# A decoder layer in one kernel: expert tiles with a transposed first layer, copied weights, and all 71 tiles written out

### Which function is being tuned?

```python
x = x + attn(layernorm(x)); x = x + xattn(layernorm(x), ctx)   # attention, then a recurrence
def ffn(x, router_W, router_b, W1, b1, W2, b2):                # x = x + ffn(layernorm(x))
    probs = softmax(einsum('bsd,de->bse', x, router_W) + router_b)
    mask  = one_hot(argmax(probs), N_EXPERTS)                  # top 1 of 8
    gates = mask * probs
    h = relu(einsum('bsd,edf->besf', x, W1) + b1)              # 128 -> 512
    y = einsum('besf,efd->besd', h, W2) + b2                   # 512 -> 128
    return einsum('bse,besd->bsd', gates, y)
```

### Which lines change?

The first layer now has the weights as its stationary operand, in four chunks of 128 columns, and gives the hidden layer already transposed, so the four transposes of `hb` go. VectorE copies the expert's 128x512 block of `w1_sb` to `w1_e` two tiles ahead. The bias `b1` now lies along partitions (`b1T`, a 128x32 table in place of one of 128x4096), and bias and ReLU are one operation for each chunk: three chunks on ScalarE, the fourth on VectorE. `etab` holds the expert's number alone. There are 71 tiles in place of 72, and all are written out.

```diff
-NT = B * T // P + NE
+NT = B * T // P + NE - 1
...
-                        step(nc.vector.tensor_scalar(tex[:, :], tex[:, :], float(NE - 1), None, ALU.min))
-                        step(nc.vector.tensor_scalar(etab[:, 0, :], tex[:, :], float(FF), None, ALU.mult))
-                        step(nc.vector.tensor_scalar(etab[:, 1, :], tex[:, :], float(D), None, ALU.mult))
+                        step(nc.vector.tensor_scalar(etab[:, :], tex[:, :], float(NE - 1), None, ALU.min))
...
             def run_tiles(eng, step):
-                head = RING + 6
-                for j in range(head):
-                    step(j, j % RING)
-                body = (NT - 2 - head) // RING * RING
-                with eng.Fori(head, head + body - RING + 1, RING) as j:
-                    for k in range(RING):
-                        step(j + k, (head + k) % RING)
-                for j in range(head + body, NT + 1):
-                    step(j, j % RING)
+                for j in range(NT + 1):
+                    step(j, j % RING, j == 0)
+
+            def expert(eng, j):
+                return eng.value_load(etab[0:1, bass.ds(j, 1)], min_val=0, max_val=NE - 1)
...
-                    def hidden(j, u, col):
+                    def hidden(j, u):
                         pe.wait_ge(a_xt, j + 1)
-                        wait(pe, v_hb, j - 1)
-                        nc.tensor.matmul(psH[:, u, :], xgT[:, u, :], w1_sb[:, bass.ds(col, FF)],
-                                         start=True, stop=True).then_inc(p_h, 1)
-                    def turn_hidden(j, u):
-                        pe.wait_ge(v_hb, j + 1)
+                        pe.wait_ge(v_w1, j + 1)
                         wait(pe, a_ht, j - 1)
+                        wait(pe, v_ht, j - 1)
                         for c in range(FC):
-                            mm = nc.tensor.transpose(psHT[:, u, c * P:(c + 1) * P], hb[:, u, c * P:(c + 1) * P], ident[:, :])
-                        mm.then_inc(p_ht, 1)
-                    def output(j, u, col):
+                            h = psHa[:, u, c * P:(c + 1) * P] if c < FC - 1 else psHv[:, u, 0:P]
+                            mm = nc.tensor.matmul(h, w1_e[:, u, c * P:(c + 1) * P], xgT[:, u, :], start=True, stop=True)
+                            if c == FC - 2:
+                                mm.then_inc(p_ha, 1)
+                        mm.then_inc(p_hv, 1)
+                    def output(j, u, e):
                         pe.wait_ge(a_ht, j + 1)
+                        pe.wait_ge(v_ht, j + 1)
                         wait(pe, v_yb, j - 1)
                         for c in range(FC):
-                            mm = nc.tensor.matmul(psY[:, u, 0:P], hT[:, u, c, :], w2_sb[:, bass.ds(col + c * P, P)],
+                            mm = nc.tensor.matmul(psY[:, u, 0:P], hT[:, u, c, :], w2_sb[:, bass.ds(e * FF + c * P, P)],
                                                   start=(c == 0), stop=(c == FC - 1))
                         mm.then_inc(p_y, 1)
...
-                    def step(j, u8):
+                    def step(j, u8, fresh):
                         u = u8 % 2
-                        if tile(j + 1):
-                            next_col = first_column(j + 1)
-                        if tile(j - 1):
-                            before_col = first_column(j - 1)
                         if tile(j + 2):
                             turn(j + 2, (u8 + 2) % RING)
-                        if tile(j):
-                            turn_hidden(j, u)
                         if tile(j + 1):
-                            hidden(j + 1, 1 - u, next_col)
+                            hidden(j + 1, 1 - u)
                         if tile(j - 1):
-                            output(j - 1, 1 - u, before_col)
+                            output(j - 1, 1 - u, expert(pe, j - 1))
...
-                    def relu(j, u):
-                        act.wait_ge(p_ht, j + 1)
+                    def relu(j, u, e):
+                        act.wait_ge(p_ha, j + 1)
                         wait(act, p_y, j - 1)
-                        nc.scalar.activation(hT[:, u, :, :].rearrange("p c n -> p (c n)"), psHT[:, u, :],
-                                             ACT.Relu).then_inc(a_ht, 1)
+                        for c in range(FC - 1):
+                            ins = nc.scalar.activation(hT[:, u, c, :], psHa[:, u, c * P:(c + 1) * P], ACT.Relu,
+                                                       bias=b1_sb[:, bass.ds(e * FC + c, 1)])
+                        ins.then_inc(a_ht, 1)
...
-                    def add_b1(j, u):
-                        col = dve.value_load(etab[0:1, 0, bass.ds(j, 1)], min_val=0, max_val=(NE - 1) * FF)
-                        dve.wait_ge(p_h, j + 1)
-                        wait(dve, p_ht, j - 1)
-                        nc.vector.tensor_tensor(hb[:, u, :], psH[:, u, :], b1_sb[:, bass.ds(col, FF)], ALU.add).then_inc(v_hb, 1)
+                    def weights(j, u, e):
+                        wait(dve, p_hv, j - 1)
+                        nc.vector.tensor_copy(w1_e[:, u, :], w1_sb[:, bass.ds(e * FF, FF)]).then_inc(v_w1, 1)
+
+                    def relu(j, u, e):
+                        c = FC - 1
+                        dve.wait_ge(p_hv, j + 1)
+                        wait(dve, p_y, j - 1)
+                        nc.vector.tensor_scalar(hT[:, u, c, :], psHv[:, u, 0:P], b1_sb[:, bass.ds(e * FC + c, 1)], 0.0,
+                                                ALU.add, ALU.max).then_inc(v_ht, 1)
...
+                        if tile(j + 2):
+                            of[(k + 2) % RING] = expert(dve, j + 2)
+                            weights(j + 2, u, of[(k + 2) % RING])
                         if tile(j + 1):
-                            add_b1(j + 1, 1 - u)
+                            relu(j + 1, 1 - u, of[(k + 1) % RING])
                         if tile(j - 1):
-                            add_b2(j - 1, 1 - u)
+                            add_b2(j - 1, 1 - u, of[(k - 1) % RING])
                             finish(j - 1, (u8 + RING - 1) % RING)
```

More of the change, by code:

```diff
@@ L51, in decoder_kernel @@
 def decoder_kernel(nc, x, ctxT, wqT, wkT, wvT, wi0T, wh0T, bi0, bh0, wi1T, wh1T, bi1, bh1,
-                   xwq, woT, bo, rw, rb, w1, b1, w2, b2, out):
+                   xwq, woT, bo, rw, rb, w1, b1T, w2, b2, out):
     x1_dram = nc.dram_tensor("x1_scratch", [B, T, D], F32, kind="Internal").ap()
@@ L79, in decoder_kernel @@
         w2_sb = X[:, NE * FF:]
-        etab = sbp("etab", [P, 2, NT], I32)
+        etab = sbp("etab", [P, NT], I32)
         rtab = sbp("rtab", [P, NT], I32)
-        b1_sb = sbp("b1_sb", [P, NE * FF])
+        b1_sb = sbp("b1_sb", [P, NE * FC])
         s_const = sem("s_const")
@@ L961, in _ @@
                                    w2.rearrange("e (c p) n -> p e c n", p=P)).then_inc(d_w, 16)
-                    sync.dma_start(b1_sb[:, :], b1.rearrange("(a e) f -> a (e f)", a=1).broadcast_to([P, NE * FF])).then_inc(d_w, 16)
+                    sync.dma_start(b1_sb[:, :], b1T).then_inc(d_w, 16)
                     sync.wait_ge(g_c, 2 + 6 + 2 * NE)
@@ L1509, in decoder_kernel @@
             xgT = sb("xgT", [P, 2, P])
-            hb = sb("hb", [P, 2, FF])
+            w1_e = sb("w1_e", [P, 2, FF])
             hT = sb("hT", [P, 2, FC, P])
@@ L1515, in decoder_kernel @@
             psX = ps("psX5", [P, 2, 512])
-            psH = ps("psH", [P, 2, 512])
-            psHT = ps("psHT", [P, 2, 512])
+            psHa = ps("psHa", [P, 2, 512])
+            psHv = ps("psHv", [P, 2, 512])
             psY = ps("psY", [P, 2, 512])
@@ L1522, in decoder_kernel @@
             a_xt = sem("a_xt5")
-            p_h = sem("p_h")
-            v_hb = sem("v_hb")
-            p_ht = sem("p_ht")
+            v_w1 = sem("v_w1")
+            p_ha = sem("p_ha")
+            p_hv = sem("p_hv")
             a_ht = sem("a_ht")
+            v_ht = sem("v_ht")
             p_y = sem("p_y")
@@ L1534, in run_tiles @@
             def run_tiles(eng, step):
-                head = RING + 6
-                for j in range(head):
-                    step(j, j % RING)
-                body = (NT - 2 - head) // RING * RING
-                with eng.Fori(head, head + body - RING + 1, RING) as j:
-                    for k in range(RING):
-                        step(j + k, (head + k) % RING)
-                for j in range(head + body, NT + 1):
-                    step(j, j % RING)
+                for j in range(NT + 1):
+                    step(j, j % RING, j == 0)
+            def expert(eng, j):
+                return eng.value_load(etab[0:1, bass.ds(j, 1)], min_val=0, max_val=NE - 1)
             def tile(j):
-                return not isinstance(j, int) or 0 <= j < NT
+                return 0 <= j < NT
             with nc.Block() as block:
@@ L1557, in load, with step @@
                         sync.dma_start(xr[:, u, :], xs_dram[bass.ds(row, P), :]).then_inc(d_x[u], 16)
-                    def step(j, u):
```

(94 more changed lines are left out.)

### What does the profiler show before the change?

The page is one execution under the profiler, slowest core; times in us unless marked ns, Lnnn a source line. Parts: engine busy times, 40 slices in busy tenths (PEclk is TensorE's granted clock), DMA queues, the critical chain, the costliest instruction groups (busy, mean ns, idle before and its releaser), DMA issues. The chain is left out here.

```text
span 1651.8 us, 86284 instructions
## 1 busy us (share of the span) xinstructions
PE 1395.1 (84%) x34396; PEld 1215.9 (74%) x34397; DVE 1139.0 (69%) x4573; ACT 737.2 (45%) x2083; POOL 430.7 (26%) x1194
## 2 busy tenths in 40 slices
PE   1627777777558999999999999999999999499997
PEld 1426666666437998888888888888888889366665
DVE  5879888888674677666776666666676666545454
ACT  2427777777523444444444444444444444133332
POOL 0000000000010233333333333333333333323333
PEclk9759998999858999999999999999999999689999
DMA  7000000000144000000000000000000000122221
GB/s 242 1 1 1 0 0 0 0 0 0 43 118 132 13 18 16 14 14 11 14 14 13 14 14 14 14 14 11 14 14 13 14 15 16 45 85 76 72 72 42
DMA packets 42140, 50.64 MB, mean 31 GB/s; under 512 B 5674, under 2 KB 33836, under 8 KB 41800
## 3 DMA queue, kind: packets, MB, share of 16 engines
q1 hardware_dynamic: 35376, 34.98, 7.3%
q0 software_dynamic: 5376, 12.66, 2.2%
q10 hardware_dynamic: 1304, 1.86, 0.3%
HBM read 30.52 MB, written 19.48 MB: 30 GB/s over the span
## 5 line engine op out<-in xcount | busy, mean ns | idle before, releaser
L452 POOL TENSOR_TENSOR X<-X,yv 128x128 f32 (+1 forms) x64 | 29.4, 459 | 412.4 <-DVE yv L662 412.4
L1059 PE MATMUL sc_ab<-h_a,KH 128*128 128x48 f16 (+2 forms) x4096 | 124.5, 183 | 5.1 <-issue 2.2
L1059 PE MATMUL sc_ab<-h_b,KH 128*128 128x48 f16 (+2 forms) x4096 | 123.7, 183 | 0.0
L1059 PEld LDWEIGHTS sc_ab<-h_a,KH 128*128 128x128 f16 x4096 | 113.5, 96 | 9.7 <-DVE h_a L1396 2.3
L986 PE MATMUL z_a<-h_a,WL 128*128 128x64 f16 x2304 | 113.2, 194 | 7.6 <-DVE h_a L1388 1.9
L1109 PEld LDWEIGHTS mx_ab<-pmv_b,VH 128*128 128x128 f16 x4096 | 107.0, 96 | 16.3 <-DVE pmv_b L1439 16.3
L1109 PE MATMUL mx_ab<-pmv_b,VH 128*128 128x16 f16 x4096 | 112.9, 169 | 5.3 <-DVE pmv_b L1439 0.4
L986 PE MATMUL z_b<-h_b,WL 128*128 128x64 f16 x2304 | 112.4, 194 | 5.1 <-DVE h_b L1388 0.4
L1132 ACT ACTIVATE gt_a<-z_a,sc 128x256 f32<-128x256 f32 x128 | 60.6, 474 | 121.1 <-PE z_a L986 121.1
L1059 PEld LDWEIGHTS sc_ab<-h_b,KH 128*128 128x128 f16 x4096 | 113.9, 96 | 0.0
L1109 PEld LDWEIGHTS mx_ab<-pmv_a,VH 128*128 128x128 f16 x4096 | 112.0, 97 | 2.1 <-issue 1.1
(11 more groups left out here) (297 smaller groups left out, 3756.5 us busy)
## 6 DMA issues: line engine op xcount, KB each, us to landing
xr<-sorted_x SPq DMA_DIRECT2D x72, 129.0 KB, 2.1
XT<-in_ctxT SPq DMA_DIRECT2D x1, 4096.0 KB, 13.5
x_scratch<-X SPq DMA_DIRECT2D x1, 4096.0 KB, 16.1
x1r<-x_scratch SPq DMA_DIRECT2D x64, 64.0 KB, 1.8
X<-in_w SPq DMA_DIRECT2D x1, 2048.0 KB, 9.1
b_sb<-in_b SPq DMA_DIRECT2D x1, 2048.0 KB, 22.8
sorted_x<-zt SPq DMA_DIRECT2D x12, 129.0 KB, 9.5
out<-ys,xr POOLq DMA_INDIRECT x72, 2.3
```

The costliest lines, as they stand in the source:

```text
L452: nc.gpsimd.tensor_tensor(xrow, xrow, yv[:, 1 - u, :, :].rearrange("p (g a) d -> p a g d", g=4), ALU.add).then_inc(g_x1, 1)
L1059: mm = nc.tensor.matmul(A.S[:, WIDE * n:WIDE * n + streamed(n)], KH[:, k, pair * P:(pair + 1) * P], A.h[1][:, 2 * n:2 * n + streamed(n) // ...
```

### What were the times without the change?

| what | us |
|---|---|
| median of three runs (lowest to highest) | 1651.74 (1650.35 to 1654.31) |
| the profiled execution: its own time, its span | 1653.54, 1651.8 |
| expert stage: first transpose starts / first second-layer matmul starts | 1446.19 / 1456.23 |
| expert stage: second layers of the last two tiles start (16 matmuls), last scatter starts | 1640.46, 1644.62 |
| TensorE matmul busy in 1500 to 1550, 50 us | 46.64 at granted clock 1.00 |
| VectorE, ScalarE, GpSimd busy in the same 50 us | 24.77, 16.52, 17.96 |
| second layers in the chain that ended last, typical gap of two starts in the loop / gap at a turn of the loop (1528.77 to 1532.03) | 2.60 to 2.65 / 3.26 |
| VectorE: add of b2 from PSUM, 128x128, mean | 0.291 |
| ScalarE: copy of a turned tile from PSUM, 128x128, mean | 0.277 |

### What was expected?

TensorE was taken to bound the expert stage, at 2.0 us a tile: 70 gaps make 140 us against about 185, saving 45, and tables about 0.5. So 1651.7 - 46 gives about 1606 us, 8 times in 10 between 1594 and 1626.

### Did it help?

The kernel now needs 2.2% less time.

| what | us |
|---|---|
| changed kernel, median of four runs (lowest to highest) | 1614.16 (1612.31 to 1615.79) |
| kernel before beside it, median of four | 1651.05 |
| ratio, 95% interval | 0.9775 (0.9755 to 0.9795) |
| the profiled execution: its own time, its span | 1615.79, 1614.0 |
| first transpose starts / first second-layer matmul starts | 1446.31 / 1457.19 |

The kernel is 36.9 us faster, 8 us slower than the 1606 forecast and inside the range. The groups by line from 1400 us on show the new operations (busy us, mean ns of one, idle before).

What follows compares the result with a forecast made beforehand.

Steps and rivals of the forecast that it cites:

- TensorE bounds the stage: Expert stage: TensorE, busy 46.64 of 50 us before the change, sets the pace, with the chain of waits through its matmuls.
- the forecast of 1.94: TensorE's own time for a new tile: turn 0.16, first layer 0.89 and second layer 0.89 make 1.94 us.
- the step that failed: Claim for TensorE in the expert stage that its inputs were made a step earlier, so its waits should not end last.
- Writing out brings an old tile from 2.64 us to 2.41: Tile loop: written-out code would take 2.41 us a tile, not 2.64, and save about 0.65 per loop turn.
- TensorE needs nothing in its step that wasn't made a step earlier.: Expert stage: TensorE's inputs are ready a step ahead, so waits for them should not end last; 1.94 us a tile.
- VectorE's sum: VectorE's work per tile: copy, ReLU, add of b2 and finish, 1.62 us, about 1.9 with a wait and register load.
- The sum: Second layers, first to last tile: 70 gaps of 2.0 us make 140 against about 185; with tables, 1651.7 - 46.
- the 0.5 us credited to the shorter tables: Table building: its two shortened steps were to save about 0.5 us.
- The strongest way to the other side: Register loads, dependent addresses and code fetching hold VectorE or TensorE to 2.75 us a tile, about 1659 us; slower: chance 0.03.

### Why was the prediction right, and where it fell short?

**What made it faster.** The main cause is that the new first layer takes work off TensorE, worth about 27 us in straight code and about 17 in a loop. With the 72 old tiles merely written out, the kernel took 1641.73 us beside 1653.01 (ratio 0.9937). With the new layer and 71 tiles but 48 of them in a loop, it took 1635.57 (0.9900). Both together are the change, 0.9775. So in straight code the new layer with its one tile fewer is worth 0.0162 of 1651 us, about 27 us, and with the new layer writing out is worth 0.0125, about 21 us; as each ratio is known to 0.002, both are known to about 5 us.

Where the 27 us come from is read from starts of TensorE's operations. In the old straight code the four transposes hold it for 0.45 us of a tile of 2.45, and the first layer for 0.86. The new first layer holds it for 0.90, and a tile takes 1.90 us where nothing waits, and 2.09 on average in the change. No run put the transposes back alone or left out the one tile alone, which by the old tile's time is worth an estimated 2.5 us.

The shares overlap because a loop is dearer with the new layer. A turn of the loop added about 0.65 us in the old kernel. With the new layer VectorE stood 3.12 us over one turn, so the copy of the weights, and TensorE behind it, came late, and the gap between two scatters there was 4.51 to 4.60 us. In the profile of that run the expert stage also began 5.2 us earlier than in the change (first transpose at 1441.15 and 1446.31), which no run explains. From the first transpose to the end the profiles give 205.6 us for the kernel before, 194.1 with the old layer written out, 192.0 with the new layer in the loop and 167.7 for the change, so writing out beside the new layer may be worth nearer 24 us.

**TensorE bounds the stage.** Right as a floor. Its own order takes 1.90 us a tile where nothing holds it, shown with the copies made three tiles ahead and sixteen places for loaded rows in place of eight (1600.67 us); the forecast of 1.94 for it was close. In the change itself the wait of the step that failed holds a tile to 2.09.

**Writing out brings an old tile from 2.64 us to 2.41.** Right in direction. The old tiles written out took 2.45 in the mean, and the gain was 11.3 us. Reading the start of the loop kernel as a sample of all straight code was slightly too good.

**"TensorE needs nothing in its step that wasn't made a step earlier."** This step failed. The copy for a first layer is made in the same span in which that layer is due. VectorE's ReLU waits until the second layer has read `hT`, of which there are two buffers; then the add, the finish, a gap of 0.40 us with a register load and the copy of 0.43 follow in order, and the first layer begins 0.07 us after the copy. That round is 4.16 us for two tiles against 3.80 of TensorE's own work. With four buffers for `hT`, the wait gone, the kernel took 1604.47 us. With the copies made three tiles ahead most tiles came to 1.90 us, but TensorE paused for loaded rows and the kernel took 1612.15; with sixteen places for rows as well it took 1600.67, and with these sixteen places alone it stayed at 1615.77. That tells the round from a delay in TensorE's own issue and from the loads.

**VectorE's sum.** The forecast of 1.9 us a tile was fair as work: the copy took 0.43 and not up to 0.69, the ReLU 0.35 and not 0.29, and with the add, the finish and the gap of 0.40 they make 1.81. It was used as a load beside TensorE's 1.94, which it fits under. What counted was its place in a round with TensorE, not its sum. On the copy the Trainium skill, "VectorE: DVE Perf Modes", section "What auto-detection actually checks", says that a single source and a destination both in SBUF, with outermost sizes both even or equal, let the engine take its two-port double rate. The trace is in line with it: 427 ns for the copy of 128x512, 691 for the add of that size, which reads two sources, one of them in PSUM.

**The sum.** Forecast were 70 gaps of 2.0 us from the first to the last second layer, 140 us. Measured: 1603.82 - 1457.19 = 146.6 us, 2.09 us each. Those 6.6 us are most of the 8 that the forecast was short; the first second layer also began 0.96 us later than before (1457.19 and 1456.23), and the 0.5 us credited to the shorter tables does not show in the first transpose (1446.31 and 1446.19). The time lies in the range because the range allowed up to 2.25 us a tile, not because this wait was foreseen. The tail is about the same, 10.2 us from the last second layer to the end.

**The strongest way to the other side**, 2.75 us a tile by register loads and straight code, did not come. VectorE's gap with a register load is 0.40 us a tile, inside the round above.

### What carries over to other kernels?

Add up the round, not only each engine's work: where one engine's buffer is freed by another, follow the shortest way from that release through the in-order queue to the work that needs it, and divide by the number of tiles the buffers allow. Look at what a freed wait will uncover: with the copies three tiles ahead, most tiles came down to 1.90 us and the kernel hardly moved (1612.15 us), until it got more places for loaded rows too (1600.67). A gap that the profile puts down to "issue" but that ends just behind another engine's operation, as 0.07 us after the copy here, may be a hidden wait: an experiment can tell.

### What was not expected of the hardware?

TensorE counted as busy 49.14 of 50 us in the changed kernel, although 0.2 us of every 2.1 was lost: the modelled ends of pipelined matmuls cover short gaps. The starts show them, and so do the weight loads, busy for 46.23 of these 50 us, and for 49.20 with four buffers for the hidden layer. With the copies made three tiles ahead, a scatter of one tile was done 2.75 us after its issue in one place of the chain and 4.39 in another; eight places for loaded rows, enough at 2.1 us a tile, were too few at 1.9 in that kernel, and only now and then too few with four buffers for the hidden layer.
